# Graph attention on one core: three operands of the edge pass read from PSUM

## The edit

The weights and the column numbers are put in a PSUM bank of their own ("apart"), and so is the partition number. The comparison for sel reads the column numbers there, value reads the weights there, and the spread is compared by tensor_tensor against the partition number instead of by tensor_scalar. ScalarE writes the weights twice: into PSUM for value, and beside the rows, as before, for the sums. To make room, the ends lose their bank and share that of the transposes; they are taken out of the tails, done later in the order of work, and wait for the readers of that bank.

```diff
-WEAVE = (("product", 0), ("late", 2), ("score", 0), ("up", 0), ("product", 1), ("top", 0), ("late", 3),
-         ("score", 1), ("weigh", 0), ("product", 2), ("tail", 0), ("score", 2), ("product", 3), ("tail", 1),
+WEAVE = (("product", 0), ("late", 2), ("score", 0), ("up", 0), ("product", 1), ("top", 0), ("late", 3), ("ends", 0),
+         ("score", 1), ("weigh", 0), ("product", 2), ("tail", 0), ("ends", 1), ("score", 2), ("product", 3), ("tail", 1),
          ("score", 3), ("turn", 0))
-ACT_WEAVE = (("late", 2), ("weigh", 0), ("late", 3), ("tail", 0), ("tail", 1))
+ACT_WEAVE = (("late", 2), ("weigh", 0), ("late", 3), ("ends", 0), ("tail", 0), ("ends", 1), ("tail", 1))
...
+        pse = turned[:, P + G * H:P + G * H + QC]
         psa = ps("sums", [P, SUMS * BANKED])
-        pse = ps("end_sums", [P, 512])
+        apart = ps("apart", [P, 512])
+        cols = apart[:, 0:P]
+        weight = apart[:, P:P + G * H]
+        part = apart[:, P + G * H:P + G * H + 1]
...
-            if what == "late":
+            if what in ("late", "ends"):
                 return later(turn, -2) if begun >= 2 else None
...
+            v.tensor_copy(cols, keep["cols"][:, :]).then_inc(s_clear, 1)
+            v.tensor_copy(part, keep["part"][:, :]).then_inc(s_clear, 1)
...
-                dve_p.tick(v.tensor_scalar(spread[:, turn[0] % 2, :], rel[:, turn[0] % 2, :],
-                                           keep["part"][:, 0:1], None, ALU.is_equal), turn, "spread")
+                dve_p.tick(v.tensor_tensor(spread[:, turn[0] % 2, :], rel[:, turn[0] % 2, :],
+                                           bc(part, [P, G * P]), ALU.is_equal), turn, "spread")
...
-                    dve_p.tick(v.tensor_tensor(sel[:, at:at + 2, :], bc(keep["cols"][:, :].unsqueeze(1), [P, 2, P]),
+                    if m == 0:
+                        act_p.wait(dve, turn, "weights")
+                    dve_p.tick(v.tensor_tensor(sel[:, at:at + 2, :], bc(cols.unsqueeze(1), [P, 2, P]),
                                                bc(tab[:, turn[0], 2 * m:2 * m + 2, 0:1], [P, 2, P]),
                                                ALU.is_equal), turn, f"sel{m}")
-                    if m == 0:
-                        act_p.wait(dve, turn, "weights")
...
                     dve_p.tick(v.tensor_tensor(values, values,
-                                               bc(kv[:, turn[0], 2 * m:2 * m + 2, KV:KV + H].unsqueeze(3), [P, 2, H, DH]),
+                                               bc(weight[:, 2 * m * H:2 * (m + 1) * H]
+                                                  .rearrange("p (j h) -> p j h", h=H).unsqueeze(3), [P, 2, H, DH]),
                                                ALU.mult), turn, f"value{m}")
...
                     elif what == "turn":
+                        if begun >= 2:
+                            act_p.wait(pe, later(turn, -2), "ends1", beside=s_clear)
...
-                    if m % 2 == 1:
...
+                elif what == "ends":
+                    if m:
+                        act_p.wait(pe, turn, "ends0")
+                    else:
+                        dve_p.wait(pe, after or later(turn, 1), "maxima")
+                        if not earliest:
                             act_p.wait(pe, later(turn, -1), "ends1")
+                    for q in range(HALF):
+                        j = m * HALF + q
+                        mm = t.matmul(pse[32 * q:32 * q + 2, :], tab[:, turn[0], j, 2:4], kv[:, turn[0], j, D:ROW],
+                                      start=True, stop=True)
+                    pe_p.tick(mm, turn, f"ends{m}")
...
+                    act_p.tick(s.activation(weight, below[:, :], ACT.Exp, scale=SCALE), turn, "weights")
                     act_p.tick(s.activation(kv[:, turn[0], :, KV:KV + H], below[:, :].rearrange("p (j h) -> p j h", h=H),
-                                            ACT.Exp, scale=SCALE), turn, "weights")
+                                            ACT.Exp, scale=SCALE), turn, "weights_kv")
```

More of the change, by code:

```diff
@@ L472, in is_first @@
     return turn[1] is None and turn[0] == 0 and turn[2] == 0
-CLEARED = 3
+CLEARED = 5
 def values_of(nc, engine, ap, most):
@@ L542, in edge_pass @@
         pe_p.begin([f"q{m}" for m in range(PAIRS)] + ["score_t", "max_t"]
-                   + [f"sums{j}" for j in range(HALF)] + ["ends0"] + [f"sums{j}" for j in range(HALF, G)] + ["ends1"])
-        act_p.begin(["weights"] + [f"acc{j}" for j in range(HALF)] + ["ends0"]
-                    + [f"acc{j}" for j in range(HALF, G)] + ["ends1"])
+                   + [f"sums{j}" for j in range(G)] + ["ends0", "ends1"])
+        act_p.begin(["weights", "weights_kv"] + [f"acc{j}" for j in range(G)] + ["ends0", "ends1"])
         def fill(sems, depth, turn):
@@ L689, in _ @@
             v.memset(blank[:, :], 0.0).then_inc(s_clear, 1)
-            v.memset(pse[:, :], 0.0).then_inc(s_clear, 1)
+            v.memset(turned[:, :], 0.0).then_inc(s_clear, 1)
+            v.tensor_copy(cols, keep["cols"][:, :]).then_inc(s_clear, 1)
+            v.tensor_copy(part, keep["part"][:, :]).then_inc(s_clear, 1)
             dve.wait_ge(s_clear, CLEARED)
@@ L836, in body, with rest @@
                         rest(owner_of(what, turn, begun), what, m, places, is_first(owner_of(what, turn, begun)))
-            def rest(turn, what, m, places, earliest=False):
+            def rest(turn, what, m, places, earliest=False, after=None):
                 lane = turn[0] % 2
@@ L850, in rest @@
                         act_p.wait(pe, later(turn, -1), f"acc{G - 1}")
+                    if m == 0:
+                        act_p.wait(pe, turn, "weights_kv")
                     for j in (2 * m, 2 * m + 1):
@@ L853, in rest @@
                                            start=False, stop=True, skip_group_check=True), turn, f"sums{j}")
-                    if m % 2 == 1:
[L855 to L859, removed]
-                            act_p.wait(pe, later(turn, -1), "ends1")
[L861 to L865, removed]
+                elif what == "ends":
[4 more added lines that the diff above has]
+                        if not earliest:
+                            act_p.wait(pe, later(turn, -1), "ends1")
+                    for q in range(HALF):
[3 more added lines that the diff above has]
+                    pe_p.tick(mm, turn, f"ends{m}")
             for bank in range(SUMS):
@@ L872, in _ @@
             groups_of(pe, body)
-            rest(later(LAST_TURN, -1), "late", 2, {})
+            before = later(LAST_TURN, -1)
+            rest(before, "late", 2, {})
             rest(LAST_TURN, "top", 0, {})
-            rest(later(LAST_TURN, -1), "late", 3, {})
-            for m in range(PAIRS):
+            rest(before, "late", 3, {})
+            rest(before, "ends", 0, {})
+            rest(LAST_TURN, "tail", 0, {})
+            rest(before, "ends", 1, {})
+            for m in range(1, PAIRS):
                 rest(LAST_TURN, "tail", m, {})
+            rest(LAST_TURN, "ends", 0, {}, after=LAST_TURN)
+            rest(LAST_TURN, "ends", 1, {})
         @block.scalar
@@ L920, in rest @@
                         act_p.tick(s.copy(psa[:, bass.ds(spent, QC)], blank[:, :]), turn, f"acc{j}")
[L921 to L927, removed]
+                elif what == "ends":
+                    pe_p.wait(act, turn, f"ends{m}")
+                    if turn[0] % 2 == 0 and m == 0:
+                        room_for_ends(turn)
+                    act_p.tick(s.copy(ends[:, turn[0] // 2, 2 * lane + m, :], pse), turn, f"ends{m}")
             def body(turn, begun=4, end=False):
@@ L937, in _ @@
             places = {}
-            rest(later(LAST_TURN, -1), "late", 2, places)
+            before = later(LAST_TURN, -1)
+            rest(before, "late", 2, places)
             rest(LAST_TURN, "weigh", 0, places)
-            rest(later(LAST_TURN, -1), "late", 3, places)
-            for m in range(2):
-                rest(LAST_TURN, "tail", m, places)
+            rest(before, "late", 3, places)
+            rest(before, "ends", 0, places)
+            rest(LAST_TURN, "tail", 0, places)
+            rest(before, "ends", 1, places)
+            rest(LAST_TURN, "tail", 1, places)
             for m in range(2, PAIRS):
                 rest(LAST_TURN, "tail", m, {})
+            for m in range(2):
+                rest(LAST_TURN, "ends", m, {})
             act_p.wait(act, (3, None, GROUPS // 4 - 1), f"acc{G - 1}")
```

## The program it belongs to

```python
scores = jnp.einsum('ehd,ehd->eh', q[dst], k[src]) * scale      # H = 8 heads of DH = 32
m = jax.ops.segment_max(scores, dst, num_segments=n)
ex = jnp.exp(scores - m[dst])
z = jax.ops.segment_sum(ex, dst, num_segments=n)
attn = ex / z[dst]
agg = jax.ops.segment_sum(attn[:, :, None] * v[src], dst, num_segments=n)
```

## Baseline

| what | us |
|---|---|
| median of 3 runs | 4461.81 (4454.36 to 4464.98) |
| the profiled execution's own time | 4448.2 |
| its span | 4446.4 |
| busy: TensorE | 3665.5 (82%) |
| busy: VectorE | 3232.2 (73%) |
| busy: GpSimd | 2060.4 (46%) |
| busy: ScalarE | 1682.0 (38%) |

### Profiler output for the unedited kernel

The page is one execution under the profiler, slowest core; times in us unless marked ns, Lnnn a source line. Parts: engine busy times, 40 slices in busy tenths (PEclk is TensorE's granted clock), DMA queues, the critical chain, the costliest instruction groups (busy, mean ns, idle before and its releaser), DMA issues. The chain is left out here.

```text
span 4446.4 us, 82525 instructions
## 1 busy us (share of the span) xinstructions
PE 3665.5 (82%) x17048; PEld 2431.1 (55%) x17048; DVE 3232.2 (73%) x7299; ACT 1682.0 (38%) x4755; POOL 2060.4 (46%) x1938
## 2 busy tenths in 40 slices
PE   1777888889888857999988889898898658888488
PEld 1444555555555535777765555554555337777377
DVE  4777999889988865555548889998998766666501
ACT  0111555555555521222214555555555402222021
POOL 2113777777777720000007777777777500000022
PEclk8998999999999978999999999999999979999699
DMA  4224777777777731111117777777777512222011
GB/s 73 85 85 136 221 220 222 214 216 220 216 214 215 215 103 34 50 57 59 59 50 222 216 212 218 216 219 209 217 217 215 166 51 71 82 74 84 21 50 39
DMA packets 357834, 640.43 MB, mean 144 GB/s; under 512 B 107755, under 2 KB 199981, under 8 KB 357594
## 3 DMA queue, kind: packets, MB, share of 16 engines
q0 software_dynamic: 140144, 457.44, 34.7%
q1 hardware_dynamic: 217610, 182.03, 13.8%
HBM read 570.14 MB, written 69.95 MB: 144 GB/s over the span
## 5 line engine op out<-in xcount | busy, mean ns | idle before, releaser
L673 POOL DMA_INDIRECT edge_kv<-kv,edge_idx x1664 | 1858.9, 1117 | 540.7 <-issue 428.9
L852 PE MATMUL edge_sums<-edge_kv,edge_sel 128*128 128x272 f32 x3328 | 977.8, 416 | 151.0 <-ACT edge_sums L920 123.4
L805 PE MATMUL edge_q<-qc,edge_spread 128*128 x3328 | 920.3, 400 | 143.6 <-DVE edge_kv L715 117.2
L919 ACT COPY acc<-edge_sums x1664 | 642.8, 386 | 868.9 <-PE edge_sums L852 709.8
L852 PEld LDWEIGHTS edge_sums<-edge_kv,edge_sel 128*128 128x128 f32 x3328 | 565.5, 189 | 447.9 <-issue 369.7
L805 PEld LDWEIGHTS edge_q<-qc,edge_spread 128*128 128x128 f32 x3328 | 582.0, 192 | 411.1 <-issue 352.9
L715 DVE TENSOR_TENSOR edge_kv<-edge_kv,edge_q 128x512 f32<-128x512 f32 x832 | 564.2, 678 | 223.6 <-DMA edge_kv<-kv,edge_idx 212.9
L920 ACT COPY edge_sums<-edge_blank 128x272 f32 x1664 | 658.1, 395 | 0.0
L764 DVE TENSOR_TENSOR edge_kv<-edge_kv 128x512 f32<-128x512 f32 x832 | 564.5, 678 | 0.9 <-ACT edge_kv L909 0.9
L722 DVE TENSOR_REDUCE edge_score<-edge_kv 128x16 f32<-128x512 f32 x832 | 559.6, 673 | 0.2
L758 DVE TENSOR_TENSOR edge_sel<-cols,edge_tab 128x256 f32<-128x256 f32 x832 | 341.0, 410 | 0.0
(11 more groups left out here) (367 smaller groups left out, 3971.6 us busy)
## 6 DMA issues: line engine op xcount, KB each, us to landing
edge_rel<-step_rel SPq DMA_DIRECT2D x208, 256.0 KB
edge_kv<-kv,edge_idx POOLq DMA_INDIRECT x1664, 3.8
edge_flags<-step_flags SPq DMA_DIRECT2D x416, 32.0 KB
picked<-last_picked SPq DMA_DIRECT2D x25, 513.0 KB, 5.2
kv<-first_kv_out SPq DMA_DIRECT2D x25, 512.0 KB
kv<-middle_kv_out SPq DMA_DIRECT2D x25, 512.0 KB
end_rows<-edge_ends SPq DMA_DIRECT2D x416, 8.5 KB
h<-first_h SPq DMA_DIRECT2D x25, 256.0 KB
```

The source lines that it names most:

```text
L673: nc.gpsimd.indirect_dma_start(kv[:, turn[0], j, 0:KV], None, dram["kv"], bass.IndirectOffsetOnAxis(ap=idx[:, turn[0], j:j + 1], axis=0)). ...
L805: mm = t.matmul(psq[m % QBUFS][:, j % 2, :], spread[:, turn[0] % 2, j * P:(j + 1) * P], qc[:, bass.ds(at[j % 2], D)], start=True, stop=True)
L852: pe_p.tick(t.matmul(psa[:, bass.ds(place[j % 2], QC)], sel[:, j, :], kv[:, turn[0], j, D:ROW], start=False, stop=True, skip_group_check=T ...
L919: s.copy(acc[:, bass.ds(at, QC)], psa[:, bass.ds(bank, QC)])
```

## A guess before measuring

Gathers set the pace at 11.37 us a group; after the change VectorE would, at 10.75 plus 0.2 us of waits, 10.95. Saving 0.42 us times 208 groups, 87 us, gives 4,375 us; range 4,330 to 4,435 us.

## On the chip

The edit saved 3.1% of the run time.

The changed kernel takes 4321.02 us (median of 8 runs, 4319.41 to 4331.47) where the kernel before took 4461.04 beside it: a ratio of 0.9694, 95% interval 0.9682 to 0.9705. That is 140 us less; 87 had been forecast, and the time lies 9 us under the lower end of the range.

A forecast was written before the change was run, and what follows sets the result against it.

The forecast's parts named there:

- the gathers stop waiting for VectorE: Edge pass: with one PSUM operand each in comparison, weighing and spread, eight gathers need 8 x (0.95 + 0.30) = 10.0 us.
- the gather which begins at 1207.86 us: Old timeline: begun while VectorE compares and weighs, it takes 1.71 us, until shortly after the weighing ends; others take 0.94.
- the price of the spread: On VectorE, 1024 elements by tensor_tensor take about 1,215 ns where tensor_scalar takes 765: 0.45 us more a group.
- VectorE needs 10.75 us and becomes the limit: Edge pass, per group: VectorE's own work of about 10.3 us plus 0.45 for the spread exceeds the gathers' 10.0 us.
- 0.2 us for waits on TensorE: Added per group to VectorE's time, as TensorE is 89% busy and its moved end products share a bank with the transposes.
- The way to slower that had been named: Gathers stay as long and the longer spread adds its 0.45 us to all 208 groups: 4,555 us; chance of slower 0.08.

## Review

### Why the time fell by 140 us and not by 87

**The main cause, and right in the prediction: the gathers stop waiting for VectorE.** The prediction read from the timeline that a gather is long when it begins while VectorE compares or weighs (sel and value) with all operands in SBUF, and short when VectorE reads PSUM. With the operands in PSUM the mean gather fell from 1,119 to 947 ns, and eight of them with their 0.30 us pauses from 11.4 to 10.0 us. With everything of the change kept except the operands' place, the gain was gone: 4457.3 us against 4461, gathers of 1,130 ns. With only value's weights moved back to SBUF the gathers lengthened to 1,036 ns. So the gain is due to the operands' place; the moved ends add at most 0.5% to it. The Trainium skill's page "SBUF — State Buffer", section "Who interferes with whom", says that a VectorE instruction with two SBUF inputs contends with GpSimd's reads, and that one with at most one SBUF input outside the 2-port modes does not; the trace agrees: gathers that began in value took 1.22 us in the mean before and 0.95 with its weights in PSUM. The same section says that a probe saw tensor_tensor not stall a DMA that GpSimd issues; the indirect gathers here are stalled by it (947 to 1,036 ns by one operand), and the measurement decides.

One reading was loose: that the gather which begins at 1207.86 us, while VectorE compares and weighs, lasts its 1.71 us until shortly after the weighing ends. The weighing's record ends at 1208.75 us (1208.08 + 0.67) and the gather at 1209.57, 0.82 us later. The next long ones in the timeline before, of 1.32 and 1.49 us, end 0.81 us after theirs (start us, us):

```profile
1210.95 0.69 DVE L764 TENSOR_TENSOR edge_kv<-edge_kv 128x512 f32<-128x512 f32 x1
1211.13 1.32 POOL L673 DMA_INDIRECT edge_kv<-kv,edge_idx  x1 [0.30 <-issue]
...
1214.01 0.68 DVE L764 TENSOR_TENSOR edge_kv<-edge_kv 128x512 f32<-128x512 f32 x1
1214.01 1.49 POOL L673 DMA_INDIRECT edge_kv<-kv,edge_idx  x1 [0.30 <-PE edge_sums L852]
```

So a stalled gather has most of its 0.95 us still before it when VectorE's instruction ends. The sum does not hang on it, since it used the 0.95 us of a gather that is not stalled.

**Right: the price of the spread.** For the one-hot comparison by tensor_tensor instead of tensor_scalar some 0.45 us more on VectorE was forecast; it went from 765 to 1,208 ns. The Trainium skill's page "VectorE: DVE Perf Modes", section on the SBUF-source errata, gives (N + 151) / 0.96 ns for an fp32 tensor_tensor, an estimate of 1,224 ns for 1,024 elements; the trace has 1,208, with one input in bf16 and the other in PSUM.

**Wrong: "VectorE needs 10.75 us and becomes the limit".** The prediction took VectorE's work before as 10.3 us a group, the period less its idle time, added 0.45 us for the spread, and put 0.2 us for waits on TensorE on top: 10.95 us. The period measured is 10.72. Two things failed in this step.

First, VectorE's own work was taken too large, and this is the term that made the forecast miss. With half the columns of the sums by destination taken off TensorE, VectorE ran without a pause, busy 199.72 of 200 us, at 10.52 us a group, not 10.75. Period less idle time overstates the work, because an instruction that follows without a wait starts before the last one's record ends. In VectorE's timeline before the change (start us, us):

```profile
1209.35 0.69 DVE L715 TENSOR_TENSOR edge_kv<-edge_kv,edge_q 128x512 f32<-128x512 f32 x1
1209.95 0.75 DVE L697 TENSOR_SCALAR edge_spread<-edge_rel,part 128x1024 f32<-128x1024 bf16 x1
...
1212.15 0.40 DVE L737 TENSOR_TENSOR_SCAN edge_up<-edge_flags,edge_turned 64x128 f32<-64x128 f32 x1
1212.75 0.69 DVE L715 TENSOR_TENSOR edge_kv<-edge_kv,edge_q 128x512 f32<-128x512 f32 x1 [0.20 <-PE edge_q L805]
```

The product that takes 0.69 us holds the engine for 0.60. Before a wait that overlap is lost: the scan holds it for its whole 0.40 plus the 0.20 of idle time. The kernel before had 1.7 waits for rows a group, so by an estimate some 0.14 us (1.7 x 0.08) counted as work was really the tail of waits. Another 0.07 us is that the four products and four weighings of a group came out 10 and 7 ns shorter in the changed kernel (678 to 668 and 678 to 671 ns); why was not tried.

Second, VectorE is not the limit; TensorE's queue is, with VectorE 0.2 us a group behind it. With the spread put back to its short form, 0.45 us less work a group on VectorE, the kernel took 4324.2 us, the same, and VectorE only waited longer for TensorE (44.9 us in place of 12.3 in 800 us). In the changed kernel TensorE never waits for VectorE in these 800 us: of its 10.72 us a group 9.8 are matmuls, 0.6 are pauses in which it waits for nothing that the profile shows, and 0.2 are waits for ScalarE. With half the columns of the sums taken off TensorE the period fell from 10.72 to 10.52 us with the long spread and from 10.71 to 10.27 with the short one. So in the changed kernel TensorE holds 10.72 us, VectorE 10.52 and the gathers 10.0. Group by group the distance from spread to spread is mostly 10.5 to 10.7 us and about every fourth 11.0 to 11.4; the queues' loops hold four groups, and once in four TensorE's unexplained pause before the products with q is 0.94 us instead of 0.4 to 0.56. What fills that pause was not tried. The longer spread costs nothing here, since it lies under TensorE's time, but its PSUM operand brings nothing more either: the kernel with the spread put back is as fast.

The sum then reads: forecast 10.75 + 0.20 = 10.95 us a group; measured 10.52 + 0.20 = 10.72. The mis-sized term is VectorE's work, by 0.23 us a group or 48 us over 208 groups, of the 53 us by which the forecast fell short. That the 0.2 us for waits came out is luck: it had no working behind it, and it stands for TensorE's queue as the limit, not for a delay now and then. The period fell by 0.62 us in the profiled executions, 129 us over 208 groups; the medians lie 140 us apart, and the profiled execution of the kernel before, with 4448.2 us, is shorter than all eight that were timed beside the change (4451 to 4465).

The way to slower that had been named, gathers as long as before and the longer spread paid in full, did not come about: the gathers fell to 947 ns.

### What to carry to other kernels

When gathers that GpSimd issues set the pace, look in the timeline at what VectorE does at the start of the long ones; moving one of two SBUF operands to PSUM can free them, and did so without lengthening a tensor_tensor (678 to 671 ns), though a tensor_scalar that became one went from 765 to 1,208. After such a release compare every engine's own time a group, not only the next busy one, and take that time from starts of instructions that follow without a wait, since period less idle time overstates it. And before a test that takes work off an engine, check that the work taken is not hidden: three of four small products that ran at the same time cost 0.02 us together.

### What the runs showed of the hardware

- An indirect gather took about 0.95 us of GpSimd's time when VectorE had no instruction with two SBUF tensors, nor the tensor_scalar spread, in flight at its start or just behind; otherwise it waited. Through sel and value one after the other a gather took 1.71 us, and the longest between 700 and 1300 us, through spread, sel and value, 2.49.
- A gather that waited for a weighing ended 0.81 to 0.82 us after the weighing's record.
- Four matmuls that each write 2 partitions in another quarter took 0.64 us (8 passes of 272 columns); one alone took 0.62 (2 passes).
- Comparing 1,024 bf16 numbers takes 765 ns by tensor_scalar from SBUF and 1,208 ns by tensor_tensor with a PSUM operand; the same weighing of 512 takes 671 ns with its weights in PSUM and 678 with them in SBUF.
- A VectorE record overlapped the next one by 0.07 to 0.09 us when nothing waited: the 0.69 us product was followed after 0.60 us, the 0.40 us scan after 0.33.
